# Gathers behind the scatter of their round, and ranks right behind the marks, in an expert-choice layer

### What does this kernel compute?

```python
h = xf @ W_router + b_router
Sm = jax.nn.softmax(h, axis=-1)
G_ek, idx_ek = jax.lax.top_k(Sm.T, k)          # k = 256 tokens for each of 32 experts
tokens = xf[idx_ek]                            # gather
...
up = jnp.einsum('gjkh,ghf->gjkf', tok_g, W_up) + b_up[:, None, None, :]
act = jax.nn.silu(up).reshape(E, k, D_FF)      # D_FF = 341
Eout = jnp.einsum('ekf,efh->ekh', act, W_down) + b_down[:, None, :]
weighted = G_ek[..., None] * Eout
y = jnp.zeros((bs, H), dtype=x.dtype).at[idx_ek.reshape(-1)].add(weighted.reshape(-1, H))
```

### What was edited?

On GpSimd, the gather of expert n+3 is issued ahead of the scatter of expert n as before while n+3 is under 16, and behind it from there on. On TensorE, the ranks of the first half are multiplied right behind the marks, the token rows of the last two batches come behind the ranks and behind the blocks, and three groups of spins fall away. On VectorE, the second scan of the first half comes behind the first two steps, and the other two steps behind the first list.

```diff
+        LATE = E // 2
...
-            for n in range(-3, E):
-                e = n + 3
-                if e < E:
-                    pool.wait_ge(slots_listed, e // 2 + 1)
-                    if e >= 4:
-                        pool.wait_ge(rows_turned, e - 3)
-                        pool.wait_ge(eo_ready, e - 3)
...
+            for e in range(3):
+                gather(e)
+            for n in range(E):
+                if n + 3 < LATE:
+                    gather(n + 3)
+                scatter(n)
+                if LATE <= n + 3 < E:
+                    gather(n + 3)
...
             marks(0)
+            ranks(0)
             token_rows(B - 2)
-            spin(5, 4)
-            ranks(0)
+            blocks(0)
             token_rows(B - 1)
-            spin(4, 0)
-            blocks(0)
-            spin(2, 0)
...
             scanned(0)
-            scanned(1)
             chosen(0)
             firsts(0)
-            steps(0, 4)
+            steps(0, 2)
+            scanned(1)
             listed(0)
+            steps(2, 4)
             listed(1)
```

More of the change, by code:

```diff
@@ new lines, in gather @@
+            def gather(e):
+                pool.wait_ge(slots_listed, e // 2 + 1)
+                if e >= 4:
+                    pool.wait_ge(rows_turned, e - 3)
+                    pool.wait_ge(eo_ready, e - 3)
+                for h in range(2):
+                    pool.indirect_dma_start(
+                        xg[:, e % 4, h, :], None, table,
+                        bass.IndirectOffsetOnAxis(ap=rowi[:, 2 * e + h:2 * e + h + 1], axis=0))\
+                        .then_inc(rows_gathered[e % 4], 16)
@@ new lines, in scatter @@
+            def scatter(n):
+                if n == 0:
+                    for b in range(5):
+                        pool.wait_ge(token_rows_written[b], 16 * len(range(b, B, 5)))
+                pool.wait_ge(eo_ready, n + 1)
+                pool.wait_ge(tokens_listed, n // 2 + 1)
+                if n >= 1:
+                    pool.wait_ge(rows_scattered[(n - 1) % 2], 32 * ((n - 1) // 2 + 1))
+                for h in range(2):
+                    pool.indirect_dma_start(
+                        out, bass.IndirectOffsetOnAxis(ap=toki[:, 2 * n + h:2 * n + h + 1], axis=0),
+                        eo[:, n % 4, h, :], None, compute_op=ALU.add).then_inc(rows_scattered[n % 2], 16)
```

### Where does the old version spend its time?

One profiled execution on the slowest core, in us unless ns is written; L12 is line 12 of the kernel. 1 busy time (PEld: TensorE's weight loads), 2 busy tenths in 40 slices (PEclk: granted clock), 3 DMA queues, 4 the chain that ended last, 5 costly groups with the idle time before them and its releaser, 6 DMA issues.

```text
span 456.0 us, 7352 instructions
## 1 busy us (share of the span) xinstructions
PE 320.8 (70%) x2614; PEld 236.6 (52%) x2614; DVE 276.5 (61%) x955; ACT 161.1 (35%) x315; POOL 234.1 (51%) x220
## 2 busy tenths in 40 slices
PE   4361377999999887778868767788756756658610
PEld 3311343677877763455537656675545544546510
DVE  4369994898888588968786987767531222221010
ACT  4032106855655458512224322333322222223300
POOL 3260001865555240000037888878888788888752
PEclk9966556999999997999898888799997889897865
DMA  7705798310000040356222333333333333333321
GB/s 242 255 1 120 241 256 230 85 25 3 1 1 2 1 124 1 103 140 167 60 57 43 49 50 41 45 47 51 41 46 48 51 37 47 47 51 44 42 22 17
DMA packets 39522, 33.48 MB, mean 73 GB/s; under 512 B 7521, under 2 KB 34455, under 8 KB 39231
## 3 DMA queue, kind: packets, MB, share of 16 engines
q1 hardware_dynamic: 26879, 21.46, 17.5%
q0 software_dynamic: 12608, 11.56, 16.0%
HBM read 21.04 MB, written 11.97 MB: 72 GB/s over the span
## 4 chain that ended last, share of the span: by engine, by line
PE 34%; DVE 26%; POOL 12%; DMA 11%; issue 8%; ACT 5%; SPq 3%; POOLq 0%; DVEq 0%; ACTq 0%
POOL out_dram L622 8%; DVE arB L1448 6%; DMA arC<-rows,rowi 5%; PE ps L967 5%; PE ps L977 4%; PE ps L729 4%; PE ps L740 4%; POOL arC L608 4%; PE ps L677 3%; PE ps L730 3%; SPq L529 3%; DVE oh L1203 2%; DVE mx L1296 2%; PE ps L779 2%; PE ps L796 2%
## 5 line engine op out<-in xcount | busy, mean ns | idle before, releaser
L622 POOL DMA_INDIRECT out_dram<-arC,toki x64 | 103.6, 1619 | 28.6 <-issue 14.8
L1563 DVE TENSOR_SCALAR arC<-ps,arC 128x128 f32<-128x128 f32 x64 | 19.5, 346 | 94.6 <-PE ps L977 94.6
L608 POOL DMA_INDIRECT arC<-rows,rowi x64 | 64.2, 1003 | 23.5 <-issue 18.9
L967 PE MATMUL ps<-arC,arA 128*128 128x256 f32 (+1 forms) x192 | 64.7, 476 | 15.5 <-ACT arC L1158 15.5
L1166 ACT ACTIVATE arC<-ps,bup 128x256 f32<-128x256 f32 (+1 forms) x96 | 42.9, 472 | 47.0 <-PE ps L967 46.8
L977 PEld LDWEIGHTS ps<-arA,arC 128*128 128x128 f32 (+1 forms) x384 | 56.7, 221 | 5.2 <-issue 2.5
L977 PE MATMUL ps<-arA,arC 128*128 128x128 f32 (+1 forms) x384 | 55.7, 302 | 0.8 <-DVE arC L1563 0.8
L967 PEld LDWEIGHTS ps<-arC,arA 128*128 128x128 f32 (+1 forms) x192 | 36.9, 211 | 29.6 <-ACT arC L1158 23.2
L1158 ACT ACTIVATE arC<-ps 128x256 f32<-128x256 f32 x32 | 12.3, 383 | 86.7 <-PE ps L954 84.0
L1448 DVE SCALAR_TENSOR_TENSOR arB<-arB,cand 128x288 bf16<-128x288 f32 x84 | 39.2, 517 | 1.0
L954 PE MATMUL ps<-cf,arC 128*128 128x128 f32 x64 | 14.3, 307 | 32.8 <-DMA arC<-rows,rowi 32.8
(11 more groups left out here) (253 smaller groups left out, 677.5 us busy)
## 6 DMA issues: line engine op xcount, KB each, us to landing
out_dram<-arC SPq DMA_DIRECT2D x16, 256.0 KB, 2.6
arC<-keys POOLq DMA_DIRECT2D x2, 1024.0 KB, 5.8
arA<-in_w_up SPq DMA_DIRECT2D x1, 1364.0 KB
arA<-in_w_down SPq DMA_DIRECT2D x1, 1360.0 KB
arA<-factors SPq DMA_DIRECT2D x6, 216.0 KB
rows<-arB SPq DMA_DIRECT2D x1, 1024.0 KB
arC<-rows,rowi POOLq DMA_INDIRECT x64, 2.6
out_dram<-arC,toki POOLq DMA_INDIRECT x64
```

Of the source, the lines that this page charges most:

```text
L608: pool.indirect_dma_start(xg[:, e % 4, h, :], None, table, bass.IndirectOffsetOnAxis(ap=rowi[:, 2 * e + h:2 * e + h + 1], axis=0))\
L622: pool.indirect_dma_start(out, bass.IndirectOffsetOnAxis(ap=toki[:, 2 * n + h:2 * n + h + 1], axis=0), eo[:, n % 4, h, :], None, compute_o ...
L967: mm(ps[0:n, 1 + k, 0:CAP], wup[:, e // GS, k * P:k * P + n], xgT[:, e % 2, :], start=True, stop=True).then_inc(up_ready, 1)
```

### What were the times without the change?

| what | value |
|---|---|
| median of 3 runs | 460.81 us (460.57 to 460.87) |
| the profiled execution's own time | 457.83 us |
| its span in the profile | 456.0 us |
| TensorE busy | 320.8 us (70%) |
| VectorE busy | 276.5 us (61%) |
| ScalarE busy | 161.1 us (35%) |
| GpSimd busy | 234.1 us (51%) |
| mean granted TensorE clock | 0.864 |
| scatters on GpSimd | 64, mean 1619 ns |
| gathers on GpSimd | 64, mean 1003 ns |

### What happened to the run time?

Slower: a run takes 2.8% more time than it did.

The changed kernel takes 474.26 us (median of 6 runs, 472.7 to 475.18) against 461.05 us for the kernel before in the same comparison: a ratio of 1.0282, 95% interval 1.0261 to 1.0302, or 13 us more. The profiled execution itself took 474.33 us, with a span of 472.5 us and a mean granted TensorE clock of 0.837.

A forecast was written before the change was run, and what follows sets the result against it. GpSimd's indirect DMAs were taken to set the pace from the scatter of expert 12 on. The sum was 460.8 + 10 (waits for late results) + 1 (front) = 472 us, with landing waits at 0; range 463 to 481.

The forecast's parts named there:

- GpSimd's indirect DMAs set the pace in the second half: From the scatter of expert 12 on, two scatters and two gathers take 6.41 us a round and TensorE waits for rows.
- The lead falls to 7.7 us: GpSimd's queue reaches scatter e-1 7.7 us after gather e's second half starts; result ready after 7.06 us, half clock 9.86.
- Three to four full losses: Second half: slow rounds lose up to 3.0 us each at the scatter, 3 to 4 full losses expected: +10 us.
- A fast round loses 0.2 us at most: Second half: in a round at full granted clock, GpSimd's wait for the result costs 0.2 us at most.
- The last gather fills one wait: GpSimd's landing waits: the last gather fills one, but scatters 12 and 13 stand bare instead; size 0.
- The front costs 1 us: Making of the first lists: token rows behind block products delay ScalarE's copy and table load; first slots 1.2 us later, +1.
- The other side: Rival: GpSimd's waits keep the clock full, earlier ranks shorten the front 1.5 us: 459.3 us; faster by over 0.2%: 0.13.

### Why was the prediction right?

The forecast was 472 us (463 to 481), slower. Measured were 474.26 us against 461.05 us. The main cause is the one forecast: with the gather behind the scatter of its round, each expert's result stands too shortly behind its own rows in GpSimd's queue, and GpSimd, which sets the pace, waits for it: 12.5 us at eight scatters of the changed kernel. With the late gathers alone the kernel took 475.93 us, ratio 1.0269 (1.0201 to 1.0337); with these and TensorE's down product ahead of the next up product 460.53 us, ratio 0.9998 (0.9961 to 1.0036). In the kernel before, the same exchange of the two products changed nothing: 461.97 us, ratio 0.9994 (0.9954 to 1.0034). Point by point:

- *GpSimd's indirect DMAs set the pace in the second half, 6.41 us a round.* Right. The stretch from scatter 12 to scatter 31 takes 121.1 to 121.6 us in the kernel before, in the kernel with only the first lists' making (the front) reordered, and in the two kernels that run down ahead of up, whatever TensorE's order.
- *The lead falls to 7.7 us, and a result at half clock needs 9.9 us.* The lead is the time from the start of an expert's second gather to the moment when the queue wants the scatter of the expert before. The numbers are right. In the changed kernel the result took 9.79 us, from 340.73 to 350.52, and the scatter began 2.38 us late. What was taken out of the lead is not one scatter, as the forecast put it, but a whole round of 6.41 us, an expert's scatter and gather: before, the lead was 14.1 us (389.00 to 403.12), and a result waited 7.1 us for its turn in that fast round and 4.3 us in a slow one (353.08 to 357.35). That the place of the result behind the next up product makes the wait, and not the order of DMAs in itself, is shown by the exchange of the two products, which took the wait away.
- *Three to four full losses of about 3 us, together 10 us.* The sum was nearly right and its two factors were not, and that they made up for each other is luck. There were eight losses, of 0.94 to 2.46 us, 12.5 us together. More rounds were slow than the 6 of 17 of the trace before, as the rounds fell into a pattern of two: a scatter that waits delays the gather behind it, TensorE then waits 3.49 to 4.86 us for rows (the first time 8.64 us) and the round that follows runs its up product in 2.76 to 2.93 us instead of 1.56 us, so that the next result is late again. The link from the longer wait to the slow round is read from the trace, and no run separates it. The forecast took the count from the trace before. Each loss is smaller, because GpSimd started only 0.28 us after the result, where 0.84 us was reckoned from the first gather, and because some rounds returned to full clock before the down product ended (1.91 us for that product in one, 2.71 us in another).
- *A fast round loses 0.2 us at most.* It lost nothing: the even scatters from 14 to 28 have no wait beyond the usual 0.30 us.
- *The last gather fills one wait for the landing of the scatter before, and another opens where the order switches: 0.* Right as a sum: three landing waits of about 2.5 us before (at scatters 29, 30, 31) and three after (at 13, 30, 31), of which the one at 30 grew by 0.6 us as its result came late. But the new one at scatter 13 also held back the gather of expert 16, and the 8.64 us wait of TensorE and the first slow round of the pattern follow it. Whether the pattern would have begun without it was not tested.
- *The front costs 1 us, as the table load comes later.* The table load did come later, 11.2 us after the write of the thresholds instead of 9.5 us, and the first gather 1.9 us later instead of the 1.2 us reckoned, with TensorE at half clock in the ranks (0.61 us for a product that took 0.39 us). The step that missed is the next one, that this delay reaches the end. With the front alone the kernel took 462.23 us, ratio 0.9996 (0.9962 to 1.0031), which shows no cost, though it leaves room for up to 1.4 us. From the landing of the first rows to scatter 11 the chain that ended last runs over VectorE's search and TensorE's products and not over GpSimd; the result of expert 2 was still 0.6 to 1.3 us later with the new front, but at scatter 9 both kernels with the new front and two of the four with the old one stand level, 87.8 to 87.9 us after the thresholds. Why the other two were 1.2 and 2.6 us ahead stays open.
- *The other side, 459.3 us, with a clock that stays full when GpSimd waits.* It didn't come; the granted clock from 340 to 440 us fell from 0.85 to 0.80.

### What carries over to other kernels?

When one queue issues both the loads and the stores of a pipeline, its order fixes how long a result may take from its load; count that lead in queue time and compare it with the slowest round, not the mean one. Shifting a load by one place behind a store cost 2.7% here (475.93 us for the kernel with that shift alone, ratio 1.0269) though no instruction was added, and an exchange on another engine that let the awaited product overtake one that the next store doesn't need gave it back (ratio 0.9998). An early delay, as in the front here, has to be followed to the stage that sets the end before it goes into a sum.

### What did the runs show of the hardware?

The wait on one engine and the clock of another went together. In the changed kernel TensorE waited 3.49 us or more before each of eight slow rounds (up product 2.76 to 2.93 us) and under 1.1 us before each fast one (1.56 us), and the two kinds alternated without fail from 341 to 450 us. One more slow round (up product 2.77 us) came at 451 us behind a wait of only 1.08 us. In the kernel before, its waits in this stage were at most 3.64 us and the slow rounds were irregular: six of them stood behind waits of 2.30 to 3.64 us, and fast ones behind waits of up to 2.61 us. With the late gathers and down ahead of up it still waited about 3.4 us before some rounds and ran one of them with its up product in 2.77 us, and nothing was lost, as the result was there 1.1 us before its scatter began.

An indirect DMA's bar on GpSimd is not its transfer: the bar of a gather is 0.98 us long, and the page of the profile has 2.6 us from issue to landing. The Trainium skill ("Perfetto Trace Analysis", DMA Instruction — SWDGE (GPSIMD)) says that the profiler's end is the moment when the descriptors are written, not when the data has moved; the two numbers here agree with it.
